# Maxima by DMA into the query stack, a lag of four steps, weights in six parts: one change to an attention and feed-forward block on eight cores

### What does this kernel compute?

```python
def attention(tokens, context):            # 16 heads of 16, 256 queries, 256 keys
    Q, K, V = split(tokens @ Wq), split(context @ Wk), split(context @ Wv)
    attn = softmax(Q @ K.T * 16 ** -0.5)
    return merge(attn @ V) @ Wo + bo

def feed_forward(x):                       # integer weights, scaled by 1/127
    return (silu(x @ wg.T) * (x @ wu.T)) @ wd.T

x = x + attention(layernorm(x), ctx)       # x: (16, 256, 256)
x = x + feed_forward(layernorm(x))
```

### What does the change do?

The maxima are no longer transposed on TensorE and copied on ScalarE. VectorE writes them as 128 x 2 f16, and the SyncE queue moves each half pair's by DMA into the row of q_stack that was blank; the pair's scores read q_stack. The queries' columns are taken alternately, so that each partition's two maxima land side by side. The maxima have three PSUM banks in turn instead of two. The pair's scores come four steps after its maxima instead of two. The copies of batch entry 0's weighed values go from VectorE to ScalarE. The feed-forward weights are loaded in six pieces instead of three, each piece one ahead of the squares of the one before.

```diff
-LAG = 2
+LAG = 4
+PIECES = 2
-        MAX_BANK = (0, 1)
+        MAX_BANK = (0, 1, 7)
...
+            def place_maxima(s):
+                b, p = divmod(s, PAIRS)
+                for e in range(2):
+                    row = q_stack[b][HALF * e + AUG:HALF * e + AUG + 1, at(p), :]
+                    sp.wait_ge(reduced_max, 2 * s + e + 1)
+                    sp.dma_start(row, neg_max[:, s, e, :]).then_inc(max_placed[s], 16)
...
+            for s in range(STEPS):
+                place_maxima(s)
...
+            def load_piece(n, i):
+                src = (wg, wu, wd)[n].rearrange("(k p) n -> p k n", p=P)
+                part = slice(src.shape[1] // PIECES * i, src.shape[1] // PIECES * (i + 1))
+                pool.dma_start(w16[n][:, part, :], src[:, part, :]).then_inc(w16_loaded[n][i], 16)
...
+            def add_squares(n, i):
+                part = slice(DK * FF // PIECES * i, DK * FF // PIECES * (i + 1))
+                flat = w16[n][:].rearrange("p k n -> p (k n)")[:, part]
+                into(sq_rough[:, n, part], flat, flat, ALU.mult)
+                if n > 0:
+                    into(sq_rough[:, 0, part], sq_rough[:, 0, part], sq_rough[:, n, part], ALU.add)
...
-            load_weights(ints, w16_loaded, 16, (0, 1))
+            load_piece(0, 0)
             weight_low("o")
             pool.wait_ge(bo_loaded, 16)
             add_bo(0)
-            add_bo(1)
-            add_squares((0,))
-            pool.wait_ge(k_stacked[1], 16 * 3)
-            pool.wait_ge(q_stacked[1][0], 16 * 3)
-            load_weights(ints, w16_loaded, 16, (2,))
-            add_squares((1, 2))
+            pieces = [(n, i) for n in range(3) for i in range(PIECES)]
+            for (n, i), following in zip(pieces, pieces[1:] + [None]):
+                pool.wait_ge(w16_loaded[n][i], 16)
+                if following:
+                    load_piece(*following)
+                add_squares(n, i)
+                if (n, i) == (0, 1):
+                    add_bo(1)
             halve_squares()
             rstd_of(2)
...
-            def copy_max(s):
-                act.wait_ge(max_transposed, s + 1)
...
-                nc.scalar.activation(q_aug[s % AUGS][:], bank(MAXIMA_BANK)[:, 0:N], ACT.Copy).then_inc(max_copied, 1)
...
-            def transpose_max(s):
...
-                nc.tensor.matmul(bank(MAXIMA_BANK)[:, 0:N], ident16[:], q_stack[b][:, at(p), :], start=True, stop=False)
-                pe.wait_ge(reduced_max, 2 * (s + 1))
-                for h in range(NT):
-                    last = nc.tensor.matmul(bank(MAXIMA_BANK)[:, P * h:P * (h + 1)],
-                                            neg_max[s % NEG_MAXES][:, h, :], ident16[:], start=False, stop=(h == NT - 1))
...
-                pe.wait_ge(max_copied, s + 1)
+                pe.wait_ge(max_placed[s], 16 * 2)
...
-                                        q_aug[s % AUGS][half(e), :], start=True, stop=True)
+                                        q_stack[b][half(e), at(p), :], start=True, stop=True)
...
-                if s == STEPS + 1:
+                if s == OUT_STEP + 2:
                     for t in range(NT):
                         project_o(0, t)
```

More of the change, by code:

```diff
@@ L35 @@
 QUADS = H // 4
-NEG_MAXES = 4
 QP = PAIRS // 2
@@ L39 @@
 SLOTS = HALF // HD
-AUGS = 3
 VW = 32
@@ L51 @@
 SQ_COLS = DK * FF // 4
-SQ_STEPS = 3 + 2 + 2
+SQ_STEPS = 3 * 2 + 2 * 2 + 2
 WARM_UPS = 16
@@ L84, in block_program @@
         ident = sb("ident", [P, P], F32)
-        ident16 = sb("ident16", [P, P], F16)
         power = sb("power", [P, NT], F32)
@@ L107, in block_program @@
         k_stack = per_batch(sb, "k_stack", [P, PAIRS, N], F16)
-        q_aug = [sb(f"q_aug{n}", [P, N], F16) for n in range(AUGS)]
         v_pad = sb("v_pad", [P, TILES, H, VW], F32)
-        neg_max = [sb(f"neg_max{n}", [P, NT, P], F16) for n in range(NEG_MAXES)]
+        neg_max = sb("neg_max", [P, NB * PAIRS, 2, NT], F16)
         probs = per_batch(sb, "probs", [P, PAIRS, 2, NT, N], F32)
@@ L157, in block_program @@
         XT_BANK = (0, 6)
-        QP_BANK, KP_BANK, VP_BANK = ((2, 1), (6, 6)), ((3, 4), (5, 5)), (4, 3)
-        MAX_BANK = (0, 1)
+        QP_BANK, KP_BANK, VP_BANK = ((2, 7), (6, 6)), ((3, 4), (5, 5)), (4, 3)
+        MAX_BANK = (0, 1, 7)
         SCORE_BANK = (2, 4)
         PV_BANK = QUADS * (6,) + (0, 6, 0, 5)
-        MAXIMA_BANK = 7
         TURN_BANK = 6
@@ L173, in block_program @@
         bo_loaded = sem("bo_loaded")
-        w16_loaded = [sem(f"w16_loaded{n}") for n in range(3)]
+        w16_loaded = [[sem(f"w16_loaded{n}_{i}") for i in range(PIECES)] for n in range(3)]
         w32_loaded = sem("w32_loaded")
@@ L192, in block_program @@
         scored_max, reduced_max = sem("scored_max"), sem("reduced_max")
-        max_transposed, max_copied = sem("max_transposed"), sem("max_copied")
-        ident16_ready = sem("ident16_ready")
+        max_placed = [sem(f"max_placed{s}") for s in range(NB * PAIRS)]
         pair_scored, pair_exp = sem("pair_scored"), sem("pair_exp")
@@ L235, in q_psum, with every_other, max_bank @@
             return bank(QP_BANK[b][i])[:, N * part.start:N * part.stop].rearrange("p (c t) -> p c t", t=N)
+        def every_other(columns, t):
+            return columns.rearrange("p (q t) -> p t q", t=NT)[:, t, :]
+        def max_bank(s, e):
+            return MAX_BANK[(2 * s + e) % len(MAX_BANK)]
         def k_psum(b):
@@ L267, in stack_keys @@
                 place(sp, k_stack[b], k_h[b], HIGH_LOW, every, k_stacked[b])
-                if b > 0:
-                    sp.wait_ge(k_lo, b + 1)
-                    place(sp, k_stack[b], k_l[b], LOW_HIGH, every, k_stacked[b])
             def stack_queries(b, i):
@@ L290, in _ @@
             sp.wait_ge(queries_blank, NB)
[L291 to L294, removed]
+            def place_maxima(s):
[4 more added lines that the diff above has]
+                    sp.dma_start(row, neg_max[:, s, e, :]).then_inc(max_placed[s], 16)
+            stack_keys(0)
+            for i in range(Q_PARTS[0]):
+                stack_queries(0, i)
+            for s in range(STEPS):
+                place_maxima(s)
+                if s == 0:
+                    sp.wait_ge(k_hi, NB)
+                    place(sp, k_stack[1], k_h[1], HIGH_HIGH, slice(0, DK), k_stacked[1])
+                if s == 1:
+                    place(sp, k_stack[1], k_h[1], HIGH_LOW, slice(0, DK), k_stacked[1])
+                if s == 2:
+                    sp.wait_ge(k_lo, NB)
+                    place(sp, k_stack[1], k_l[1], LOW_HIGH, slice(0, DK), k_stacked[1])
+                if s == 3:
+                    sp.wait_ge(q_hi, q_parts(1, 0))
+                    place(sp, q_stack[1], q_h[1], HIGH_HIGH, q_part(1, 0), q_stacked[1][0])
+                if s == 4:
+                    place(sp, q_stack[1], q_h[1], LOW_HIGH, q_part(1, 0), q_stacked[1][0])
+                    sp.wait_ge(q_lo, q_parts(1, 0))
+                    place(sp, q_stack[1], q_l[1], HIGH_LOW, q_part(1, 0), q_stacked[1][0])
             for tile in range(TILES - 1):
@@ L336, in add_bo, with load_weights @@
                     nc.gpsimd.tensor_tensor(tile, tile, bo_bc[:], ALU.add).then_inc(bo_added, 1)
-            def load_weights(places, loaded, count, which=range(3)):
-                for n in which:
+            def load_weights(places, loaded, count):
+                for n in range(3):
                     src = (wg, wu, wd)[n].rearrange("(k p) n -> p k n", p=P)
                     pool.dma_start(places[n], src).then_inc(loaded[n], count)
+            def load_piece(n, i):
+                src = (wg, wu, wd)[n].rearrange("(k p) n -> p k n", p=P)
+                part = slice(src.shape[1] // PIECES * i, src.shape[1] // PIECES * (i + 1))
+                pool.dma_start(w16[n][:, part, :], src[:, part, :]).then_inc(w16_loaded[n][i], 16)
             squares = 0
@@ L374, in _ @@
             nc.gpsimd.memset(v_pad[:, :, :, HD:HD + 1], 1.0).then_inc(pads_ready, 1)
-            for padded in neg_max:
-                nc.gpsimd.memset(padded[:], 0.0).then_inc(pads_ready, 1)
             rstd_of(0)
@@ L385, in _ @@
             neg_mean_over_std()
-            ints = [w[:] for w in w16]
             pool.wait_ge(q_stacked[0][0], 16 * 3)
             pool.wait_ge(q_stacked[0][1], 16 * 3)
-            load_weights(ints, w16_loaded, 16, (0, 1))
+            load_piece(0, 0)
             weight_low("o")
@@ L495, in reduce_max @@
             def reduce_max(s):
[L496 to L499, removed]
                 for e in range(2):
                     dve.wait_ge(scored_max, 2 * s + e + 1)
[L502 to L509, removed]
+                    nc.vector.tensor_reduce(neg_max[:, s, e, :], bank(max_bank(s, e)).rearrange("q (h k) -> q h k", h=NT), AXX,
+                                            ALU.max, negate=True).then_inc(reduced_max, 1)
             def flag_weights():
@@ L588, in _ @@
             stats_of(1, 1)
-            for s in range(STEPS):
```

(50 more changed lines are left out.)

### Where does the old version spend its time?

The page is one execution under the profiler, slowest core; times in us unless marked ns, Lnnn a source line. Parts: engine busy times, 40 slices in busy tenths (PEclk is TensorE's granted clock), DMA queues, the critical chain, the costliest instruction groups (busy, mean ns, idle before and its releaser), DMA issues.

```text
span 75.6 us, 1660 instructions; the slowest of 8 cores (73.9 to 75.6 us)
## 1 busy us (share of the span) xinstructions
PE 66.8 (88%) x621; PEld 42.8 (57%) x621; DVE 54.0 (71%) x121; ACT 45.8 (61%) x89; POOL 39.0 (52%) x47
## 2 busy tenths in 40 slices
PE   1999699699979899999999999999999899999800
PEld 1998357355554334333354446547888678888300
DVE  4517687936976998989899961977678962594730
ACT  3520566037896979899988999293534492465300
POOL 5994119757049998999999940030033655000000
PEclk9999999999999999999999999999999999999995
DMA  0779975644399940790000000000000000040040
GB/s 1 193 167 208 309 201 168 209 139 141 27 115 162 252 144 0 76 141 4 0 4 9 0 0 0 0 0 0 13 0 0 0 0 0 9 139 0 0 135 12
DMA packets 5529, 5.63 MB, mean 74 GB/s; under 512 B 496, under 2 KB 4720, under 8 KB 5520
## 3 DMA queue, kind: packets, MB, share of 16 engines
q1 hardware_dynamic: 3568, 3.67, 17.2%
q0 software_dynamic: 1376, 1.31, 12.4%
q10 hardware_dynamic: 576, 0.52, 2.1%
HBM read 4.59 MB, written 0.52 MB: 68 GB/s over the span
## 4 chain that ended last, share of the span: by engine, by line
PE 58%; DVE 10%; DMA 9%; POOL 7%; ACT 4%; issue 4%; SPq 2%; DVEq 0%; POOLq 0%; ACTq 0%
PE banks L884 10%; PE banks L1032 10%; DMA wvo_raw<-in_wvo 9%; PE banks L955 7%; PE banks L1046 6%; PE banks L897 4%; PE banks L863 4%; PE banks L968 3%; DVE xn L454 3%; PE banks L900 3%; DVE x L538 2%; PE banks L832 2%; PE banks L800 2%; PE banks L999 2%; POOL rstd L315 2%
## 5 line engine op out<-in xcount | busy, mean ns | idle before, releaser
L502 DVE TENSOR_REDUCE neg_max<-banks 128x2 f16<-128x512 f32 x32 | 20.9, 692 | 3.3 <-PE banks L884 3.3
L690 ACT ACTIVATE probs<-banks 128x1024 f32<-128x1024 f32 x16 | 16.4, 1025 | 0.0
L884 PE MATMUL banks<-k_stack,q_stack 64*128 64x256 f16 x64 | 12.1, 274 | 0.3 <-ACT q_aug L684 0.3
L917 PE MATMUL banks<-q_aug,k_stack 64*128 64x256 f16 x64 | 12.1, 274 | 0.2 <-ACT q_aug L684 0.2
L1032 PE MATMUL banks<-xt_h,w 128*128 128x256 f16 x48 | 9.2, 273 | 0.1
L1032 PE MATMUL banks<-xt_l,w 128*128 128x256 f16 x48 | 9.2, 273 | 0.0
L955 PE MATMUL banks<-probs,v_pad 128*32 128x256 f32 x128 | 9.0, 386 | 0.1
L348 POOL TENSOR_TENSOR sq_rough<-w 128x1536 bf16<-128x1536 f16 x3 | 8.2, 2747 | 0.1
L716 ACT ACTIVATE probs<-banks 128x256 f32<-128x256 f32 x12 | 4.6, 380 | 5.8 <-PE banks L1032 5.3
L417 POOL TENSOR_TENSOR probs<-probs 128x256 f16<-128x256 f32 x6 | 4.0, 677 | 7.3 <-ACT probs L720 7.2
L684 ACT ACTIVATE q_aug<-banks 128x256 f16<-128x256 f32 x16 | 6.1, 383 | 2.1 <-PE banks L900 2.0
(11 more groups left out here) (113 smaller groups left out, 129.6 us busy)
## 6 DMA issues: line engine op xcount, KB each, us to landing
x<-in_x SPq DMA_DIRECT2D x2, 256.0 KB, 6.2
wvo_raw<-in_wvo SPq DMA_DIRECT2D x2, 256.0 KB, 7.5
k_stack<-k_h SPq DMA_DIRECT2D x4, 128.0 KB, 2.3
w<-in_wg POOLq DMA_DIRECT2D x1, 384.0 KB, 7.4
w<-in_wu POOLq DMA_DIRECT2D x1, 384.0 KB, 9.0
w<-in_wd POOLq DMA_DIRECT2D x1, 384.0 KB, 5.7
out<-x SPq DMA_DIRECT2D x3, 128.0 KB, 1.7
ctx_raw<-in_ctx_t ACTq DMA_DIRECT2D x1, 256.0 KB, 4.4
```

The lines of the kernel that those rows point to most:

```text
L502: nc.vector.tensor_reduce(neg_max[s % NEG_MAXES][:, :, HALF * e], bank(MAX_BANK[e]).rearrange("q (h k) -> q h k", h=NT), AXX, ALU.max, neg ...
L690: nc.scalar.activation(probs[b][:, p].rearrange("k e j q -> k e (j q)"), banks[:, first:first + 2, :], ACT.Exp).then_inc(pair_exp, 1)
L884: last = nc.tensor.matmul(bank(MAX_BANK[e])[:, N * h:N * (h + 1)], q_stack[b][half(e), at(p), P * h:P * (h + 1)], k_stack[b][half(e), at(p ...
L917: last = nc.tensor.matmul(bank(SCORE_BANK[s % 2] + e)[:, N * k:N * (k + 1)], k_stack[b][half(e), at(p), P * k:P * (k + 1)], q_aug[s % AUGS ...
```

### How fast was the old version?

| what | value |
|---|---|
| time, median of 3 | 77.13 us (77.06 to 77.33) |
| time of the profiled execution | 77.41 us |
| span of its slowest core | 75.6 us (73.9 to 75.6 over the cores) |
| TensorE matmul busy | 66.8 us (88%) |
| VectorE busy | 54.0 us (71%) |
| ScalarE busy | 45.8 us (61%) |
| GpSimd busy | 39.0 us (52%) |
| VectorE, maxima (L502) | 20.9 us, 32 of 692 ns |
| ScalarE, exponentials (L690) | 16.4 us, 16 of 1025 ns |
| ScalarE, copies of maxima (L684) | 6.1 us, 16 of 383 ns |

### Faster or slower?

Slower: a run takes 6.2% more time than it did.

| kernel | median, us | ratio to the kernel before |
|---|---|---|
| before | 77.23 (77.06 to 77.41) | 1 |
| after | 81.99 (81.83 to 82.19) | 1.0617, 95% interval 1.0581 to 1.0654 |

The change made the kernel 4.8 us slower. The profiled execution took 82.19 us, with a span of 80.4 us on the slowest core (78.3 to 80.4). Some executions of any kernel here take a few per cent longer with a lower granted clock on the cores of one die; they are left out of the ratios, which leaves the experiment with the old weight loads one execution and no ratio, and the traces of that experiment and of the change at a lag of three are of such executions, so what their loops show is taken as a hint only.

What follows compares the result with a forecast made beforehand. The prediction took GpSimd's squares and rstd_of(2) as the bound on VectorE's normalisation and the feed-forward part. Its terms summed to a change of -0.3 to +1.0 us, likeliest +0.3: 77.4 us, between 76.0 and 78.4.

Steps and rivals of the forecast that it cites:

- the step that failed: Attention loop's end: four exponentials after the last maxima, ScalarE's tail some 5.5 us, project_o of batch entry 0 about 1.5 us earlier.
- a second miss: Attention loop: without transposes and copies VectorE needs about 1.3 us a step instead of 1.55, last maxima some 3 us earlier.
- the term the forecast hung on: GpSimd's weight squares: waits of 1 to 2.6 us, end between 49 and 50.3 us, rstd_of(2) ending between 49.7 and 51.0.
- the strongest rival: GpSimd: pieces land without a wait, squares end by 48 us, rstd_of(2) at 48.7, kernel 75.9 us; no separate chance given.

### Why was the prediction wrong?

The main cause of the slowdown is the lag of four steps between a pair's maxima and its scores. The kernel before with that lag alone, maxima and weights handled as ever, took 82.78 us beside 77.69, 6.8% slower, as much as the whole change (6.2%). From the last maxima to the matmul behind the last weighed values, the tail, it takes 10.36 us with the lag of four, 10.37 in the change, and 5.95 before. What the change saved in the loop ahead of the tail, 2.6 us, the DMAs of the maxima took back, and 1.0 us more.

- **The tail, the step that failed.** The prediction said that four exponentials would follow the last maxima, that ScalarE would need some 5.5 us for them, that batch entry 0's projection would come 1.5 us earlier and the last exponential about where it was. Measured on the slowest core, the projection began at 50.5 us instead of 46.1 and the last exponential ended at 54.4 instead of 47.3, 9.4 us behind the last maxima and not 5.5. The sum counted ScalarE's work, but the tail is a relay: the lag also moved the way out of batch entry 0 (its transposes from 41.7 to 45.6 us) behind the last maxima, and each engine works in its program's order. So ot_h, ScalarE's f16 copy of batch entry 0's turned output, waited for a copy of weighed values that stands ahead of it, that copy for TensorE, and the next weighed values for ot_l, VectorE's rest of the same output, as they share its bank. The last scores, exponential and weighed values then waited for each other. Putting ScalarE's late copies behind its exponentials cut the tail by 1.24 us, to 9.13; with a lag of three, where the copy no longer stands ahead of ot_h, it was 6.75 us in the kernel before. The rest of the relay is read from the timelines and was not taken apart by experiment.
- **The loop, a second miss.** The prediction had the last maxima 3 us earlier. Without the maxima's DMAs they came 2.6 us earlier (40.9 against 43.5 us, medians of the cores), so the reading of VectorE as the limit was right. But the prediction gave the DMAs no price at all. Each takes 0.6 us of the SyncE queue and lands after 2.4 us (median; longest 4.3), and there are 32, the first ten of them between the stacks of batch entry 1's keys and queries in one queue. TensorE waited 2.6 us in all for one of those stacks and for placed maxima. With the DMAs the last maxima ended at 44.5 us: 3.6 us back. Taking them out of the changed kernel saved 2.7 us of its time (79.75 us; 2.7% over the kernel before instead of 6.2%), less than 3.6: the kernel's time is that of its slowest core, the latest core's last maxima came only 2.9 us earlier (42.2 instead of 45.1 us), and on another core VectorE then waited for GpSimd's squares.
- **GpSimd, the term the forecast hung on.** The prediction had GpSimd's squares of the weights end between 49 and 50.3 us (its terms add up to 48.9 to 50.5) and set the time by them, as rstd_of(2), the reciprocal deviation of the second layer norm, follows them on GpSimd. They ended later, at 51.9 us: the issues took 0.6 to 0.8 us instead of 0.87, but five waits for pieces came to 5.1 us instead of 1 to 2.6. Still they cost nothing on the slowest core, since GpSimd idled 1.76 us before rstd_of(2): the attention side had become later still.

```profile
50.89 1.00 POOL L378 TENSOR_TENSOR w_sq<-w_sq 128x384 f32<-128x384 f32 x1
53.65 0.71 POOL L339 TENSOR_TENSOR rstd<-var_eps,power 128x2 f32<-128x2 f32 x1 [1.76 <-DVE var_eps L466]
```

  They are a bound in waiting: on two other cores that idle time was only 0.2 us, and with the maxima's DMAs gone, VectorE stood 1.08 us for them.
- **The other way.** The outcome named as the strongest rival, 75.9 us with GpSimd ready in time, fell with the same tail. The prediction leaned to slower, but for GpSimd's sake and by 0.3 us where 4.8 came, so that the kernel got slower at all was luck for it and no proof of its mechanism.
- **What stays open.** TensorE's granted clock fell to half speed in two stretches of about 3.4 us in the loop (0.66 and 0.69 in the means of 25 to 30 and 35 to 40 us), after TensorE had been busy 1.3 of the 3 us up to 26 and 0.5 of the 2 us up to 37; in the kernel before the cores' means were 0.989 to 1.000. With the lag alone it stayed near full too (0.988 to 1.000 over the cores) and the kernel was as slow, so the clock isn't needed for the loss; its share in the loop's 3.6 us wasn't measured. Without the maxima's DMAs six of the eight cores still had 0.89 in the mean of 26 to 41 us, so the DMAs alone don't make it. Nor was it tried to spread the maxima's DMAs over two queues.

### What carries over to other kernels?

A longer lag in a software pipeline is paid for at its end: everything tied to the step number moves behind the last step, so count there the chain across the engines in their program order, not the busy time of one. A DMA in place of an on-chip transpose saves engine time and adds latency, and here the lag that hides the latency cost more (4.4 us in the tail) than the engine time was worth (2.6 us in the loop), while with the shorter lag of three the tail was 4.4 us shorter and the kernel only 0.4 us faster. When two sides join, reckon each side's end under the change; a forecast built on one of them is only as good as the other's.

### What did the runs show of the hardware?

- A DMA of 128 elements of 4 bytes, from 128 partitions into one row, holds the SyncE queue as long as one of 128 KB does: 0.6 us each (median of 32, and the stack issues of k_h, k_l and q_l in the changed kernel).
- The landing of those DMAs spread from 1.9 to 4.3 us in one execution of the changed kernel, with a median of 2.4 (up to 5.1 on another core): a lag has to cover the slow ones, too.
- The granted clock can fall inside a loop that is busy on the whole. These are the rows of two windows of the changed kernel, 17 to 44 and 44 to 56 us (busy time and number of each engine, granted clock, DMA share, GB/s):

```profile
17.00:44.00 27.00, 20.46 (x204) 8.86 (x204) 21.42 (x36) 16.94 (x24) 18.51 (x19) 0.87 0.51 69
44.00:56.00 12.00, 8.63 (x105) 4.64 (x105) 5.72 (x17) 7.71 (x12) 8.03 (x6) 1.00 0.13 13
```

  TensorE was busy 76% of the first window and got 0.87 of its clock, the lower of its two levels in part of it; in the second it was busy 72% and got the full clock.
